# Inverse transform of a Fourier token mixer as a cosine and a sine part over half the tokens, in plain fp32, with new orders on all engines

**Profiler page.** One profiled execution on the slowest core, in us unless ns is written; L12 is line 12 of the kernel. 1 busy time (PEld: TensorE's weight loads), 2 busy tenths in 40 slices (PEclk: granted clock), 3 DMA queues, 4 the chain that ended last, 5 costly groups with the idle time before them and its releaser, 6 DMA issues.

```text
span 694.5 us, 17053 instructions
## 1 busy us (share of the span) xinstructions
PE 641.3 (92%) x6476; PEld 596.1 (86%) x6476; DVE 509.1 (73%) x1393; ACT 368.5 (53%) x881; POOL 293.0 (42%) x297
## 2 busy tenths in 40 slices
PE   3977799999999999999999999999998898989975
PEld 3966799999999998989999999999997787878864
DVE  2646496879788778888887978878785959585742
ACT  0003144546556575757564656557566757575532
POOL 0005072726434453636361734455362727272310
PEclk9999999999999999999999999999999999999998
DMA  9969745442727264037155361820202011010111
GB/s 239 276 153 193 142 97 123 90 93 70 155 58 160 67 141 95 3 78 153 42 107 118 87 124 38 181 70 2 60 9 51 25 39 34 1 37 2 36 36 36
DMA packets 64060, 61.12 MB, mean 88 GB/s; under 512 B 5547, under 2 KB 63724, under 8 KB 63852
## 3 DMA queue, kind: packets, MB, share of 16 engines
q1 hardware_dynamic: 57874, 54.47, 35.5%
q10 hardware_dynamic: 6106, 5.57, 3.0%
HBM read 40.75 MB, written 9.63 MB: 73 GB/s over the span
## 4 chain that ended last, share of the span: by engine, by line
PE 66%; issue 14%; POOL 7%; DVE 6%; ACT 2%; DMA 2%; SPq 1%; ACTq 1%; POOLq 0%; DVEq 0%
PE bank L980 62%; POOL spec_lo L442 2%; PE bank L1109 2%; POOL sm L454 2%; POOL sm L425 1%; POOL u_spec L449 1%; DVE u_spec_lo L752 1%; DVE c_n L818 1%; DMA x_raw<-in_x 1%; DMA h<-h_rows 1%; DVE sm L723 1%; ACT xln L500 1%; PE bank L1155 1%; SPq L364 1%; DVE x_t L676 1%
## 5 line engine op out<-in xcount | busy, mean ns | idle before, releaser
L980 PE MATMUL bank<-w_tok,x_t 128*128 128x192 f32 x1356 | 246.9, 333 | 22.8 <-DVE x_t L676 17.9
L980 PEld LDWEIGHTS bank<-w_tok,x_t 128*128 128x128 f32 x1356 | 222.2, 193 | 31.7 <-DMA b_tok<-in_tok_b 11.6
L449 POOL TENSOR_TENSOR u_spec<-v_own,v_cross 98x384 f32<-98x384 f32 x64 | 64.2, 1003 | 124.0 <-DVE v_cross L745 124.0
L454 POOL TENSOR_TENSOR sm<-sm,halves 98x16 f32<-98x16 f32 x16 | 46.6, 2911 | 135.1 <-DVE sm L784 135.1
L676 DVE STREAM_TRANSPOSE x_t<-x_raw 128x768 f32<-128x768 f32 x98 | 93.3, 962 | 12.5 <-DMA x_raw<-in_x 12.5
L442 POOL TENSOR_TENSOR spec_lo<-spec,spec_hi 96x392 fp32r<-96x392 f32 x64 | 75.0, 1172 | 18.7 <-ACT spec_hi L511 18.7
L500 ACT ACTIVATE xln<-h,sm 98x192 f32<-98x192 f32 x128 | 59.5, 538 | 40.4 <-DVE sm L723 40.4
L980 PE MATMUL bank<-w_p_hi,mix_t_hi 96*98 96x192 f32 (+1 forms) x256 | 66.8, 261 | 6.1 <-DVE mix_t_lo L758 6.1
L980 PE MATMUL bank<-w_v_hi,spec_hi 96*98 96x192 f32 x256 | 69.2, 270 | 0.0
L980 PE MATMUL bank<-inv_hi,u_spec_hi 98*96 98x196 f32 x256 | 68.4, 267 | 0.1
L689 DVE TENSOR_TENSOR h_rows<-bank,b_tok 128x192 f32<-128x192 f32 x98 | 34.1, 348 | 45.5 <-PE bank L980 45.5
(11 more groups left out here) (122 smaller groups left out, 1438.5 us busy)
## 6 DMA issues: line engine op xcount, KB each, us to landing
x_raw<-in_x SPq DMA_DIRECT2D x192, 168.0 KB, 5.6
out<-h_rows SPq DMA_DIRECT2D x32, 294.0 KB
h<-h_rows SPq DMA_DIRECT2D x114, 73.5 KB
x_raw<-in_x SPq DMA_DIRECT2D x16, 96.0 KB, 7.4
x_raw<-in_x ACTq DMA_DIRECT2D x16, 96.0 KB, 7.7
pack<-in_pack ACTq DMA_DIRECT2D x1, 1198.0 KB
x_raw<-in_x SPq DMA_DIRECT2D x16, 72.0 KB, 6.3
x_raw<-in_x ACTq DMA_DIRECT2D x16, 72.0 KB, 6.6
```

Of the source, the lines that this page charges most:

```text
L449: nc.gpsimd.tensor_tensor(u_spec[i % 2][:, :, :], v_own[i % 2][:, :, :], v_cross[i % 2][:, :, :], ALU.add).then_inc(s_u, 1)
L454: nc.gpsimd.tensor_tensor(sm2[:, 5:7, :, :], sm2[:, 2:4, :, :], halves[0:HALF, :, :, :], ALU.pow).then_inc(s_root, 1)
L980: return nc.tensor.matmul(dst, lhsT, rhs, start=start, stop=stop, **kw)
```

**Timings so far.**

| | before |
|---|---|
| time, median of 3 runs (lowest to highest) | 698.33 us (696.85 to 701.32) |
| time of the profiled execution, and its span | 696.37 us, 694.5 us |
| mean granted TensorE clock | 0.993 |
| TensorE matmul (PE) busy | 641.3 us (92%) |
| VectorE (DVE) busy | 509.1 us (73%) |
| ScalarE (ACT) busy | 368.5 us (53%) |
| GpSimd (POOL) busy | 293.0 us (42%) |

**Task.**

```python
h = einsum('bnd,de->bne', patches(x), W) + b                 # 64 x 196 x 192
xl = layernorm(h)
z_star = softmax(einsum('bnc,ch->bhn', xl, W_A), axis=-1)     # 12 heads
roll = z_star[:, :, (j - i) % N] / N                          # a circulant matrix of each head
V = einsum('bnc,cd->bnd', xl, W_V)
h = h + einsum(roll @ V, W_proj) + b_proj
h = h + soft_moe(layernorm(h))        # l2-normalised logits, two softmaxes, 8 experts x 4 slots, gelu
```

**Patch.** Both transforms now take the tokens at half positions (t + 0.5), so that of the inverse the cosine part is even about the middle of the 196 tokens and the sine part odd. The inverse computes both parts for the first 98 tokens alone: four plain fp32 matmuls with 98 columns an image in place of twelve fp32r ones with 196. ScalarE copies the sine part from PSUM, VectorE writes the sum for the first half of the tokens and the difference, mirrored, for the second into a new fp32 buffer mix. From it ScalarE takes the high part for the projection, and GpSimd now forms the low part. The split of u_spec and that of the inverse's table are gone, the waits follow, and every engine's order of a step is new.

```diff
-    j = np.arange(HALF)[:, None]
+    j = np.arange(HALF)[:, None] + 0.5
-    inv_c, inv_s = cos_sin(t[None], k[:, None], k[:, None])
+    inv_c, inv_s = cos_sin(t[None] + 0.5, k[:, None], k[:, None])
...
-        u_parts = [sb_parts(f"u_spec{i}", [HALF, 2, DIM]) for i in range(2)]
+        sine = [sb(f"sine{i}", [CH, 2, HALF]) for i in range(2)]
+        mix = [sb(f"mix{i}", [CH, 2, TOK]) for i in range(2)]
...
         @block.gpsimd
-                after(pool, s_u_lo, b - 1)
+                after(pool, s_E, b - 1)
...
+            def mixed_low(k, i):
+                pool.wait_ge(s_mix, k * QI + i + 1)
+                hi, lo = mix_parts[i % 2]
+                nc.gpsimd.tensor_tensor(lo[0:CH, :, :], mix[i % 2][:, :, :], hi[0:CH, :, :].bitcast(F32),
+                                        ALU.subtract).then_inc(s_mix_lo, 1)
...
+                on(spectra_low, s, 2)
+                on(spectra_low, s, 3)
                 on(spectra_sums, s, 0)
-                on(spectra_low, s, 2)
+                on(rstd, s + 1)
                 on(spectra_sums, s, 1)
-                on(spectra_low, s, 3)
-                on(rstd, s + 1)
+                on(mixed_low, s, 0)
                 on(spectra_sums, s, 2)
                 on(halves_sums, s + 1, 0)
                 on(halves_sums, s + 1, 1)
+                on(mixed_low, s, 1)
                 on(spectra_sums, s, 3)
                 on(halves_sums, s + 1, 2)
                 on(halves_sums, s + 1, 3)
+                on(mixed_low, s, 2)
+                on(mixed_low, s, 3)
                 on(spectra_low, s + 1, 0)
+                on(roots, s)
                 on(spectra_low, s + 1, 1)
-                on(roots, s)
...
         @block.scalar
-            def u_high(k, i):
+            def mixed_sine(k, i):
                 b = k * QI + i
-                act.wait_ge(s_u, b + 1)
-                after(act, s_E, b - 1)
-                nc.scalar.copy(u_parts[i % 2][0][:, :, :], u_spec[i % 2][:, :, :]).then_inc(s_u_hi, 1)
+                act.wait_ge(s_E, b + 1)
+                after(act, s_ms, b - 1)
+                odd = I[0:CH, 0:2 * TOK].rearrange("p (s c t) -> p s c t", s=2, c=2)[:, :, 1, :]
+                nc.scalar.copy(sine[i % 2][:, :, :], odd).then_inc(s_sine, 1)
...
             def mixed(k, i):
-                act.wait_ge(s_E, b + 1)
+                act.wait_ge(s_ms, b + 1)
                 after(act, s_D, b - 1)
-                nc.scalar.copy(mix_parts[i % 2][0][0:CH, :, :], two_halves(I, CH, TOK)).then_inc(s_mix, 1)
+                nc.scalar.copy(mix_parts[i % 2][0][0:CH, :, :], mix[i % 2][:, :, :]).then_inc(s_mix, 1)
...
         @block.vector
-            def u_low(k, i):
...
-            def mixed_low(k, i):
...
+            def mixed_sums(k, i):
+                b = k * QI + i
+                dve.wait_ge(s_sine, b + 1)
+                after(dve, s_mix_lo, b - 1)
+                even = I[0:CH, 0:2 * TOK].rearrange("p (s c t) -> p s c t", s=2, c=2)[:, :, 0, :]
+                odd = sine[i % 2][:, :, :]
+                nc.vector.tensor_tensor(mix[i % 2][:, :, 0:HALF], even, odd, ALU.add)
+                nc.vector.tensor_tensor(mix[i % 2][:, :, HALF:TOK][:, :, ::-1], even, odd, ALU.subtract).then_inc(s_ms, 1)
...
         @block.tensor
             def inverse(k, i):
                 b = k * QI + i
-                pe.wait_ge(s_u_lo, b + 1)
-                after(pe, s_mix_lo, b)
+                pe.wait_ge(s_u, b + 1)
+                after(pe, s_ms, b)
                 if i == 0:
                     after(pe, s_o, QI * (k - 2) + 2)
+                dst = I[0:CH, 0:2 * TOK].rearrange("p (s c t) -> p s c t", s=2, c=2)
                 for s in range(2):
                     for c in range(2):
-                        last = mm_parts(I[0:CH, s * TOK:(s + 1) * TOK],
-                                        [part[:, c, s * CH:(s + 1) * CH] for part in u_parts[i % 2]],
-                                        [part[:, c, :] for part in inv_parts], start=(c == 0), stop=(c == 1))
+                        last = mm(dst[:, s, c, :], u_spec[i % 2][:, c, s * CH:(s + 1) * CH], inv[:, c, 0:HALF])
                 last.then_inc(s_E, 1)
```

More of the change, by code:

```diff
@@ L61, in tables @@
     even_c, even_s = cos_sin(j, k_even[None], k_even[None])
-    even_s[:, 0] = (-1.0) ** j[:, 0]
+    even_s[:, 0] = (-1.0) ** np.arange(HALF)
     odd_c, odd_s = cos_sin(j, k_odd[None], k_odd[None])
@@ L207, in build @@
         w_p_parts = sb_parts("w_p", [CH + 1, 2, DIM])
-        inv_parts = sb_parts("inv", [HALF, 2, TOK])
         slots_sq = sb("slots_sq", [CH, 2, SLOTS])
@@ L297, in build @@
         s_u = sem("s_u")
-        s_u_hi = sem("s_u_hi")
-        s_u_lo = sem("s_u_lo")
         s_E = sem("s_E")
+        s_sine = sem("s_sine")
+        s_ms = sem("s_ms")
         s_mix = sem("s_mix")
@@ L612, in step @@
                 on(unit_evac, s - 1, 0)
+                on(unit_evac, s - 1, 1)
                 on(unit, s - 1, 3)
-                on(unit_evac, s - 1, 1)
-                on(u_high, s, 0)
+                on(mixed_sine, s, 0)
                 on(unit_evac, s - 1, 2)
                 on(unit_evac, s - 1, 3)
+                on(mixed, s, 0)
+                on(normed, s + 1, 0)
                 on(logits_copy, s - 1)
-                on(u_high, s, 1)
-                on(mixed, s, 0)
+                on(normed, s + 1, 1)
+                on(mixed_sine, s, 1)
                 on(dispatch_exp, s - 1)
[L622 to L626, removed]
                 on(mixed, s, 1)
                 on(normed, s + 1, 2)
+                on(combine_exp, s - 1)
+                on(dispatch_evac, s - 1)
+                on(mixed_sine, s, 2)
                 on(normed, s + 1, 3)
-                on(u_high, s, 3)
+                on(mixed, s, 2)
+                on(spectra, s + 1, 0)
+                on(spectra, s + 1, 1)
+                on(mixed_sine, s, 3)
                 on(combine_evac, s - 1)
-                on(spectra, s + 1, 0)
                 on(slots_evac, s - 1)
[L634 to L637, removed]
                 on(spectra, s + 1, 2)
                 on(spectra, s + 1, 3)
-                on(y_evac, s - 1)
+                on(mixed, s, 3)
+                on(gelu, s - 1)
                 on(heads_evac, s + 1)
                 on(heads_turned, s + 1)
+                on(y_evac, s - 1)
                 on(heads_exp, s + 1)
@@ L840, in split_weights @@
             def split_weights():
-                whole = ((w_v, w_v_parts), (w_p, w_p_parts), (inv, inv_parts))
+                whole = ((w_v, w_v_parts), (w_p, w_p_parts))
                 for w, (hi, _) in whole:
                     nc.vector.tensor_copy(hi[...], w).then_inc(s_parts, 1)
-                dve.wait_ge(s_parts, 3)
+                dve.wait_ge(s_parts, 2)
                 for w, (hi, lo) in whole:
@@ L879, in tile @@
                         f(n)
+                on(output, s - 2, 2)
                 on(unit_scale, s - 1)
                 tile(turn, 0)
[L883 to L889, removed]
                 on(norm_stats, s + 1, 0)
                 on(norm_stats, s + 1, 1)
-                on(u_low, s, 0)
+                on(output, s - 2, 3)
@@ L893, in step @@
+                on(products, s, 0)
+                tile(turn, 1)
                 on(norm_stats, s + 1, 2)
+                tile(rows, 0)
                 on(norm_stats, s + 1, 3)
+                on(norm_moments, s + 1)
+                on(products, s, 1)
+                tile(turn, 2)
                 tile(rows, 1)
-                on(norm_moments, s + 1)
-                on(slot_max, s - 1)
-                on(products, s, 2)
-                on(mixed_low, s, 0)
-                on(slot_recip, s - 1)
@@ L901, in step @@
[L901 to L907, removed]
+                on(mixed_sums, s, 0)
+                on(norm_shift, s + 1)
+                tile(turn, 3)
+                on(products, s, 2)
+                tile(rows, 2)
+                tile(turn, 4)
+                on(slot_max, s - 1)
+                on(combine_sub, s - 1)
@@ L908, in step @@
+                on(mixed_sums, s, 1)
+                on(residual, s, 0)
+                on(products, s, 3)
+                on(mixed_sums, s, 2)
+                on(slot_recip, s - 1)
+                tile(turn, 5)
                 on(combine_norm, s - 1)
                 on(slot_inputs, s - 1)
-                on(mixed_low, s, 1)
-                on(residual, s, 0)
+                on(residual, s, 1)
                 tile(rows, 3)
-                tile(turn, 4)
-                on(u_low, s, 3)
@@ L915, in step @@
-                on(mixed_low, s, 2)
-                on(residual, s, 1)
-                tile(turn, 5)
+                on(mixed_sums, s, 3)
+                tile(turn, 6)
                 on(residual, s, 2)
-                on(mixed_low, s, 3)
+                tile(rows, 4)
                 on(hidden_blocks, s - 1)
-                tile(rows, 4)
-                tile(turn, 6)
```

(42 more changed lines are left out.)

**Outcome.** The edit saved 4.8% of the run time.

| | before | after |
|---|---|---|
| time, median (lowest to highest) | 699.07 us (696.85 to 701.32), 4 runs | 665.85 us (662.56 to 669.73), 4 runs |
| ratio, 95% interval | | 0.952 (0.9484 to 0.9555) |
| profiled execution, its span | 696.37 us, 694.5 us | 669.73 us, 667.9 us |
| mean granted TensorE clock, profiled execution | 0.993 | 0.981 |

The account below looks back on a forecast made before the run. The prediction took TensorE as the limit in mid-run and waits between engines towards the end; of 51 us saved it counted 27 us for the first 48 images and 5 for the last 16, 32 us, giving 666 us (648 to 690).

Parts of the forecast that it names:

- The cost of an inverse: TensorE's inverse: four plain fp32 matmuls take 0.35 us in place of 1.14, saving 0.79 us an image, 51 us in all.
- The share that reaches the end: Of TensorE's saving, 70% counts for the first 48 images (27 us), about 40% for the last 16 (5 us).
- Its length hardly grows: Path from spectrum to projection: loses a copy, a subtraction and most matmuls, gains a copy, two additions, a slower subtraction.
- The way to the other side: GpSimd's in-order queue: added 4.7 us a step delays projections and inverses about 3.5 us, ending at 706 us; slower: 0.07.
- GpSimd's busy time: GpSimd gains the result's low part, 1.17 us an image, 75 us in all, staying near 55% of the span.
- VectorE's relief: VectorE loses two subtractions and gains two half-size operations: relieved by about 0.6 us an image, 37 us in all.

**Why the prediction was right in its time, and how its terms came out.**

The forecast was 666 us (648 to 690); the change took the kernel from 699.07 to 665.85 us. The main cause is TensorE's lighter inverse, 0.68 us in place of 1.14, in orders that let it count: with TensorE's work alone put back and all else as changed, the kernel took 692.6 us, so 26.7 of the 33 us hang on that work. But the same transform in the old orders took 709.76 us, or 701.07 us with the low part on VectorE, and gained nothing. That loss lies in the last four of the 16 steps: in the profiles they took 161.2 us with the transform in the old orders, 143.1 before and 127.7 with the change, while the ten dense steps ahead of them took 377.4, 380.3 and 376.5 us. All of the change but TensorE's lighter work was worth 6.5 us. The old transform in the new orders was not run, so what the orders do by themselves is not shown.

**The cost of an inverse was mis-sized.** The prediction took 0.35 us for four plain fp32 matmuls, half of eight records in the forward transform. Those eight records are four matmuls, for each stands as two. The inverse takes 0.68 us, and the saving is 0.46 us an image, 29 us over 64 images, not 0.79 and 51 us. The Trainium skill, "FP8 and Floating Point Precision", section "TensorE Precision Notes", says that true fp32 takes four passes through the array; an estimate from it, four matmuls of 98 columns four times over at 2.4 GHz, is 0.65 us. The trace agrees with that.

**The share that reaches the end was too small, and the rest of the change was put at nothing.** The prediction gave 70% of its saving for the first 48 images and 40% for the last 16, 27 and 5 us. Almost all of TensorE's true saving reached the end. It lay about where the forecast had it: putting TensorE's work back cost 19 us up to the end of the ten dense steps and 4 us behind them, in the profiles. In a dense step that is 1.65 us (39.95 us a step against 38.30), of which the rest of the change takes back 0.9 us (39.95 against 39.08 before). But the rest of the change also won 11.5 us in the four late steps (143.1 us before, 131.6 with TensorE's work put back), so that the whole change gained 9.9 us up to the end of the dense steps and 15.5 us in the late ones. In a late step TensorE's work fell by 2.1 us and its waits by 3.3 us (35.46 to 30.10 us). So the size of the saving was too large, the share too small and the gain in the late steps left out, and these errors cancelled; the time was right by more luck than its terms.

**"Its length hardly grows" was true of the whole path and hid the point.** From spectrum to projection the operations add up to 3.3 us before (0.51, 0.65, 1.14, 0.48 and 0.55) and 3.2 us after (0.68, 0.32, 0.70, 0.52 and 1.02). But the part ahead of the inverse fell from 1.16 us to nothing, and the part between inverse and projection rose from 1.03 to 2.56 us over three engines. In TensorE's old order the projection therefore came too early: with the transform in the old orders TensorE waited 27.7 us for the low part, in thirty waits. The new order starts inverses earlier and puts more between: for the third image of a late step 7.05 us from the start of the inverse to the projection, where it was 4.60 us before.

**The way to the other side was real, and the new orders keep it off.** The prediction named projections that wait for GpSimd's in-order queue, 3.5 us a step, and 706 us. (Its sum does not come out: 16 such steps are 56 us, which against the whole 51 us saved would end at 703 us, and on top of 666 us at 722.) Such waits came in the old orders, at 709.76 us. About 9 us of that went with GpSimd's part in it (701.07 us with the subtraction on VectorE). The rest is the longer way behind the inverse and the lower granted clock that came with the waits: in the last four steps TensorE was busy for 139.6 us at 0.89 in the old orders, and for 125.2 us at 0.97 with the change, with the same matmuls. In the new orders GpSimd has the room: with the low part on VectorE the kernel took 670.99 us, no less than with it on GpSimd. GpSimd's busy time was put at 75 us more and rose by 47: the new subtraction took 65 us, and the one it did already fell from 75.0 to 64.3 us.

**VectorE's relief did not carry the gain.** It was sized at 0.6 us an image, 37 us; its busy time fell by 28 us. Handing 27.7 us back to VectorE cost 5 us.

**What the forecast did not see: a new wait in the dense steps.** The first embedding tile of a step came late, by 0.7 us in seven steps and by 1.2 to 1.6 us in four, 10.8 us together. It is held by two small VectorE operations, which took 0.55 and 0.70 us at the median in place of 0.16 and 0.17 while GpSimd subtracts. With GpSimd's old order they fell back to 0.16 and 0.17 us and nearly all of the new wait went. The ten dense steps then took 369.3 us in place of 376.5, but the four late ones 145.6 in place of 127.7, with a new wait for the logits (12.3 us in the whole run), and the kernel 685.29 us. Moving VectorE's output addition behind the transposition left the wait as it was and the time at 670.35 us. GpSimd's old order in the dense steps with the new one in the late steps was not run. What made the start 6 us shorter was not taken apart either; with TensorE's work put back 3 us of it were left.

**What to carry to other kernels.**

Price a plain fp32 matmul by the distance between starts in the same kernel, and count how many records one call leaves before dividing. When a change moves work from ahead of a matmul to behind it, the length of the chain can stay equal and the old order of the engines still be wrong: look at how much other work stands between the matmul and its consumer, and compare it with the operations that now lie there. Compare runs by stretch before calling a part of a change necessary: here the new arithmetic took about the same 377 us of ten dense steps in old and new orders, and 161.2 against 127.7 us of the four late ones. The total alone would have said that the new arithmetic gains nothing by itself.

**What the hardware showed that was not expected.**

VectorE's small operations with two operands in SBUF are held while GpSimd runs a subtraction on SBUF: 0.16 us alone, up to 0.996 us beside GpSimd, and 0.15 to 0.17 us again in every step once GpSimd's order left that place idle. The Trainium skill, "SBUF — State Buffer", section "Who interferes with whom", states that a VectorE instruction with two SBUF inputs contends with a GpSimd instruction that reads SBUF and that the later one blocks until the first is done. The traces agree: 0.157, 0.552 and 0.996 us are the least, median and greatest time of the first one, and in one step of the changed kernel the second ends at 375.15 us, where GpSimd's third subtraction ends at 375.13.

The granted clock fell after some of the new waits. In the profile of the changed kernel TensorE waited 1.58 us for a tile, and the tile's twelve matmuls then took 3.61 us in place of 2.1; the window around them:

```profile
336.00:340.00 4.00, 3.58 (x14) 3.57 (x15) 4.00 (x11) 2.43 (x7) 1.33 (x2) 0.58 0.29 72
```

A granted clock of 0.58 is mostly the lower level of 1.2 GHz. Not every such wait did this. Of the four new waits of 1.2 to 1.6 us in that profile, three were followed by a tile of 3.6 to 3.9 us, and one was not:

```profile
302.59 2.19 PE L986 MATMUL bank<-w_tok,x_t 128*128 128x192 f32 x12 [1.58 <-DVE x_t L688]
...
336.42 3.61 PE L986 MATMUL bank<-w_tok,x_t 128*128 128x192 f32 x12 [1.58 <-DVE x_t L688]
```

None of the seven waits of 0.7 us was followed by a longer tile. The clock is part of what the waits cost: before, it was 1.00 over the ten dense and the four late steps; with the transform in the old orders it was 0.89 over the four late steps. The four runs of the changed kernel spread with the clock, from 662.56 us at 0.992 to 669.73 us at 0.981.
